# Spreading eight expert masks over 128 partitions: out of one SBUF partition each, or through DRAM

## The chip, the cores and the metric

The kernel runs on all eight cores of one Trainium2 chip. Each core takes one sequence of the batch of eight and works alone; nothing is exchanged. The metric is the device time in microseconds (us) of the slowest core; lower is better. Below, PE is TensorE, DVE is VectorE, ACT is ScalarE, POOL is GpSimd, and SP is SyncE, whose queue here only issues DMAs.

## The reference

For each sequence of 512 tokens with 128 features: a layer norm, attention with 16 heads of 8 features, a second norm, then a mixture of eight experts, of which the two with the largest gate count for a token.

```python
x = x + attn(_layernorm(x), ...)          # 16 heads, causal, plus its own residual
z = _layernorm(x)
gate = einsum('bsd,de->bse', z, W_gate)
kth = top_k(gate, 2)[0][..., -1:]
mask = softmax(where(gate >= kth, gate, -inf), axis=-1)   # [S, 8], two non-zero per token
h = relu(einsum('bsd,edh->bseh', z, W1) + b1)             # 8 experts, 512 hidden features
y = einsum('bseh,ehd->bsed', h, W2) + b2
x = x + (y * mask[..., None]).mean(axis=-2)               # mean over the experts
```

## The kernel before

**Work and order.** The tokens of a core lie in two halves of 256. Attention runs over eight stages (half, group of four heads), each with four slots, one for a head. Then come the experts. They are computed densely: every expert for every token, features on the 128 partitions and tokens along the free axis. Hidden features come in four chunks of 128. `SUMS` lists the 14 sums (expert, first token, tokens): sums 0 to 4 are experts 0 to 4 on half 0, sums 5 to 9 the same experts on half 1, sums 10 and 11 are experts 5 and 6 on all 512 tokens, sums 12 and 13 are expert 7 on half 0 and half 1. `CHUNKS` has four chunks for each sum, 56 in all, numbered n.

**A chunk.** `L1` n (PE, lines 1125 to 1127) is three matmuls of W1 with the second norm's output, in a high and a low part (`x2_hi`, `x2_lo`); `HID` n (ACT lines 757 and 761, or DVE lines 932 and 936 where n % 4 is 3) is the bias and the relu, out of PSUM; `HL` n (line 537, POOL, or DVE where n % 4 is 1) takes the low part of the hidden features; `L2` n (PE, lines 1143, 1144 and 1146) adds three matmuls into the bank of the sum. PE runs `L1` of chunk n + 10 right after `L2` of chunk n. There are four banks for `L1` and two for the sums.

**Closing a sum.** `CB` m (DVE, lines 951 and 955) multiplies the bank of sum m, plus its bias, by the expert's mask, and adds it to `y_sum`. Since features lie on the partitions and tokens along the free axis, the mask of an expert is one row of tokens that every partition needs. `CB` m waits for that row, and `L2` of sum m + 2 waits for `CB` m, which frees its bank (`sum_read`). Each engine works through its steps strictly in order, so whatever stands behind a waiting `CB` on DVE waits too.

**The masks of a half.** `GT` computes the gate, `GE` the softmax (ACT line 745, DVE lines 916 to 922). `MKT` (PE line 1108) turns the two 128 x 8 tiles of masks, so that `m_t` is 8 experts (partitions 0 to 7) by 256 tokens, and ACT line 749 copies them out of PSUM. SP (lines 571 to 583) then stores the 8 KB to a DRAM tensor `masks`, waits for that, and loads them back with two DMAs, in which each of 128 partitions reads the same rows: experts 0 and 1 into `junk`, experts 2 to 7 into the free part of `p` (`later_masks`).

```python
sp.wait_ge(m_t_ready, half + 1)
sp.dma_start(masks[:, cols], m_t[:, cols]).then_inc(masks_stored, 16)
sp.wait_ge(masks_stored, 16 * (half + 1))
```

A token row of a half is 256 float32, 1 KB, so that a half needs 8 x 128 rows of 1 KB, 1.05 MB, by either route.

**Positions.** The order of the steps on each engine is written out by hand in tables (`TENSOR_AT`, `SCALAR_BY` and others): for the experts, a step stands ahead of the named chunk's own step. On ACT `GE` of half 1 stands ahead of `HID` 22 and `MKT` of half 1 ahead of `HID` 28 (the table's 27 is a chunk of DVE). On PE `MKT` of half 1 stands ahead of `L2` 15. `X2L` (DVE line 894) computes `x2_lo` from `x2_t`, a copy in SBUF that ACT line 740 makes.

Of the kernel before, what the change touches and what calls it, by code (L numbers as in the profile page):

```python
# [106 lines left out]
TENSOR_AT = {("QS", 2): (0, 0), ("KS", 3): (0, 1), ("KP", 1): (0, 2), ("VP", 0): (0, 3), ("QP", 1): (0, 3), ("QS", 3): (1, 0),  # L110
# [7 lines left out]
VECTOR_AT = {("KP", 1): (0, 2), ("VP", 0): (0, 3), ("QP", 1): (0, 3), ("VP", 1): (1, 2), ("X1", 0, 0): (6, 0),
             ("X1", 0, 1): (6, 0), ("X1", 0, 2): (6, 0), ("X1", 0, 3): (6, 0), ("XN2", 0): (6, 3), ("X2L", 0): (6, 3),
             ("GT", 0): (7, 0), ("HID", 0): (7, 0), ("HID", 1): (7, 0), ("HID", 2): (7, 1), ("GE", 0): (7, 2), ("HID", 3): (7, 2),  # L120
             ("HID", 4): (7, 3), ("HID", 5): (7, 3)}
POOL_AT = {("XR", 0): (0, 0), ("XR", 1): (2, 0), ("X1", 0): (5, 3)}


MX_FIRST = (False, True)
NMT_AT = (3, 3)
NT_AT = (2, 2)
PV_AT = ((2, 3), (1, 2, 3, 3))
OC_AT = (0, 0)
Q2_AT = (2, 2)  # L130
NTV_AT = (1, 1)

MX_HEADS = [1, 1, 1, 1, 1, 1, 0, 2, 1, 1, 1, 1, 1, 1, 1, 1, 1, 1, 1, 1, 1, 1, 1, 1, 1, 1, 0, 0, 0, 0, 0, 0]

TENSOR_BY = {("NT", 7): 0, ("AT", 1): 2, ("WO", 1): 3, ("X2T", 1): 8, ("GT", 1): 10, ("MKT", 1): 15}
# [3 lines left out]
POOL_BY = {("X1", 1): 8}

W_HEADS = [(0, 0), (1, 2), (2, 3), (3, 0), (3, 3), (4, 0), (4, 1), (4, 3), (5, 1), (5, 2), (6, 0), (6, 3)]
W_CHUNKS = [19, 26, 28, 35]
W_ON = ["vector", "vector", "scalar", "scalar", "scalar", "vector", "scalar", "vector", "scalar", "vector", "scalar", "vector",
        "scalar", "scalar", "scalar", "scalar"]


def placed(table, at):

    return [(step[0],) + SPREADS[step[1]] if step[0] in ("KS", "QS") else step for step in table if table[step] == at]


# [17 lines left out]

def tensor_plan():  # L170

    plan = [("WARM", WARM), ("YT", 0), ("WARM", FILLER), ("KP", 0), ("QP", 0), ("WARM", FILLER)]
# [2 lines left out]
    for t, h, scores in slots():
        late = t // G
        before = (t - 1) // G
        parts = [("PV", t - 1, b) for b, at in enumerate(PV_AT[before]) if at == h] if t > 0 else []
        if h == NMT_AT[late] and t < LAST:
            plan.append(("NMT", t + 1))  # L180
        if h == NT_AT[late] and t > 1:
            plan.append(("NT", t - 2))
        if (t, h) == (0, 1):
            plan.append(("YT", 1))
        first = scores[:1] + [("ST", t, h, 0)] if MX_FIRST[late] and t + h > 0 else [("ST", t, h, 0)] + scores[:1]
        plan += first + parts[:1] + scores[1:]
        if late:
            plan.append(("ST", t, h, 1))
        plan += parts[1:] + placed(TENSOR_AT, (t, h))
# [8 lines left out]


def scalar_plan():  # L200

# [2 lines left out]
    for t, h, _ in slots():
        late = t // G
        if (t, h) == (0, 1):
            plan.append(("YT", 1))
        plan += [("EX", t, h, u) for u in range(len(units(STAGES[t][0])))]
        if h == OC_AT[late] and t > 1:
            plan.append(("OC", t - 2))  # L210
        if h == Q2_AT[late] and t < LAST:
            plan.append(("Q2", t + 1))
        plan += split(W_HEADS, 0, (t, h), "scalar") + placed(SCALAR_AT, (t, h))
    plan += [("OC", LAST - 1), ("MKT", 0), ("HID", FILL), ("OC", LAST)]
    for n in range(FILL + 1, NCH):
        plan += placed(SCALAR_BY, n)
        if HID_ON[n] == "scalar":
            plan.append(("HID", n))
        plan += split(W_CHUNKS, len(W_HEADS), n, "scalar")
    return by_heads(plan)  # L220


def vector_plan():
# [4 lines left out]
    for t, h, scores in slots():  # L228
        plan += scores
        if h == NTV_AT[t // G] and t > 1:  # L230
            plan.append(("NT", t - 2))
        plan += split(W_HEADS, 0, (t, h), "vector") + placed(VECTOR_AT, (t, h))
    plan += [("HL", n) for n in range(FILL - 1) if LO_ON[n] == "vector"] + [("NT", LAST - 1)]
    for n in range(FILL, NCH + LAG + 2):
        plan += placed(VECTOR_BY, n)
        plan += split(W_CHUNKS, len(W_HEADS), n, "vector")
        if n < NCH and HID_ON[n] == "vector":
            plan.append(("HID", n))
        if 0 <= n - 1 < NCH and LO_ON[n - 1] == "vector":
            plan.append(("HL", n - 1))  # L240
        done = n - LAG - 1
        if done >= 0 and done % C == C - 1:
            plan.append(("CB", done // C))
# [4 lines left out]
def pool_plan():

    plan = [("CONST",), ("LN1", 0), ("MASK",), ("LN1", 1), ("REST",)]  # L250
    for t, h, _ in slots():
        plan.append(("PM", t, h))
        plan += placed(POOL_AT, (t, h))
        if (t, h) in W_HEADS:
            plan.append(("W", W_HEADS.index((t, h))))
    for n in range(NCH):
        plan += placed(POOL_BY, n)
        if LO_ON[n] == "gpsimd":
            plan.append(("HL", n))
        if n in W_CHUNKS:  # L260
            plan.append(("W", len(W_HEADS) + W_CHUNKS.index(n)))
    return plan
# [924 lines left out]
```

## Time and profile before

| | us |
|---|---|
| time before, median of 3 runs (range) | 125.39 (125.23 to 125.95) |
| profiled execution, its own time | 125.36 |
| span of its slowest core (4) | 123.6 |
| spans of the eight cores | 120.2 to 123.6 |
| PE busy | 110.0 (89% of the span) |
| DVE busy | 99.4 (80%) |
| POOL busy | 89.8 (73%) |
| ACT busy | 79.0 (64%) |

The time is that of the whole execution; 1.8 us of it lie outside the span, which runs from the first to the last instruction. All times inside the trace are counted from the start of a core's span. Busy shares are averages over the whole span; what sets the end of a stretch has to be read from that stretch.

### The profile page before, as it was taken

What the parts mean: (1) busy time and instruction counts of PE and PEld (TensorE: products, weight loads), DVE (VectorE), ACT (ScalarE), POOL (GpSimd) and SP (SyncE); (2) the same over time, 40 slices, a digit from 0 to 9 for tenths busy, and PEclk for the clock granted to TensorE, in tenths of its full rate; (3) what the DMA queues carried; (4) which work ended last, traced back from release to release, by engine and by line L of the source; (5) the groups of instructions that cost most, each with busy time, mean ns of one, the idle gap of its engine ahead of it and who ended that gap; (6) DMA issues with size and microseconds to landing.
All of it is one profiled execution on the core that took longest, in us unless ns stands there. A gap on an engine that the chain in (4) does not pass through costs nothing.

```text
span 123.6 us, 2762 instructions; the slowest of 8 cores (120.2 to 123.6 us)
## 1 busy us (share of the span) xinstructions
PE 110.0 (89%) x847; PEld 91.7 (74%) x847; DVE 99.4 (80%) x299; ACT 79.0 (64%) x186; POOL 89.8 (73%) x115
## 2 busy tenths in 40 slices
PE   4879989999999699999799999889798499999971
PEld 4767779886877457756667889689797488988860
DVE  5596979777999487796887768999991699899981
ACT  2215658866967877687575577795799368976200
POOL 7399939788878566648426825979999599999800
PEclk9999999999999999999999999999999999999998
DMA  2530010134643516150150257000019900000002
GB/s 85 134 129 0 11 35 11 48 102 131 200 123 100 156 38 152 27 166 0 23 152 3 34 104 185 22 0 3 11 33 63 229 14 0 0 5 0 0 0 85
DMA packets 10429, 8.07 MB, mean 65 GB/s; under 512 B 1144, under 2 KB 9392, under 8 KB 10416
## 3 DMA queue, kind: packets, MB, share of 16 engines
q1 hardware_dynamic: 9984, 7.71, 25.3%
q10 hardware_dynamic: 432, 0.20, 0.6%
q8 instruction: 7, 0.11, 0.4%
q14 instruction: 6, 0.05, 0.2%
HBM read 6.84 MB, written 0.28 MB: 58 GB/s over the span
## 4 chain that ended last, share of the span: by engine, by line
PE 65%; DVE 10%; DMA 8%; issue 7%; ACT 6%; SPq 2%; POOL 1%; ACTq 0%
PE pv_ps L1074 8%; PE shared L1032 7%; PE st_ps L1057 6%; PE shared L1125 5%; DMA w_raw<-in_w_dram 5%; PE shared L1127 4%; PE shared L1126 4%; PE pv_ps L1143 3%; PE pv_ps L1146 3%; DMA early<-in_x_dram 3%; PE pv_ps L1144 3%; PE st_ps L1146 2%; PE st_ps L1144 2%; PE st_ps L1143 2%; PE shared L971 2%
## 5 line engine op out<-in xcount | busy, mean ns | idle before, releaser
L844 DVE CUSTOM_DVE_ANT_0 junk<-shared,mask 128x128 f32<-128x128 f32 (+1 forms) x64 | 28.8, 488 | 6.9 <-PE shared L1032 5.1
L719 ACT ACTIVATE p<-st_ps 128x384 f32<-128x384 f32 (+1 forms) x48 | 24.4, 528 | 6.7 <-PE st_ps L1057 6.4
L638 POOL TENSOR_SCALAR_AFFINE_SELECT p<-p 128x256 f32<-128x256 f32 x32 | 13.4, 428 | 12.7 <-ACT p L719 12.6
L644 POOL TENSOR_TENSOR w_lo<-w_raw,w_hi 128x512 fp32r<-128x512 f32 x16 | 20.7, 1295 | 1.8 <-ACT w_hi L731 1.4
L1032 PE MATMUL shared<-kz,q 128*128 128x128 f32 (+1 forms) x64 | 20.4, 369 | 0.7 <-DVE qn L844 0.5
L1057 PE MATMUL st_ps<-q,kz 128*128 128x256 f32 x96 | 19.1, 281 | 0.0
L1057 PEld LDWEIGHTS st_ps<-q,kz 128*128 128x128 f32 x96 | 15.7, 189 | 3.2 <-ACT p L719 1.2
L537 POOL TENSOR_TENSOR kz<-p,kz 128x256 fp32r<-128x256 f32 (+1 forms) x15 | 14.7, 995 | 2.8 <-DVE p L936 2.8
L1125 PE MATMUL shared<-x,w_lo 128*128 128x256 f32 (+1 forms) x44 | 14.0, 318 | 2.1 <-DVE p L936 1.5
L1032 PEld LDWEIGHTS shared<-kz,q 128*128 128x128 f32 x64 | 10.6, 189 | 5.2 <-issue 3.9
L757 ACT ACTIVATE kz<-shared,b_t 128x256 fp32r<-128x256 f32 (+1 forms) x17 | 8.6, 503 | 8.8 <-PE shared L1127 8.8
L1074 PE MATMUL pv_ps<-p,v_op 128*32 128x256 f32 (+1 forms) x192 | 13.0, 354 | 0.4 <-ACT o_sb L726 0.4
L1127 PE MATMUL shared<-x,w_hi 128*128 128x256 f32 (+1 forms) x44 | 13.0, 295 | 0.0
L1126 PE MATMUL shared<-x,w_hi 128*128 128x256 f32 (+1 forms) x44 | 13.0, 294 | 0.0
L537 POOL TENSOR_TENSOR kq<-p,q 128x256 fp32r<-128x256 f32 (+1 forms) x12 | 11.2, 954 | 1.7 <-DVE p L936 1.7
L537 POOL TENSOR_TENSOR kz<-early,kz 128x256 fp32r<-128x256 f32 x15 | 12.3, 841 | 0.0
L1125 PEld LDWEIGHTS shared<-x,w_lo 128*128 128x128 f32 x44 | 8.3, 188 | 3.6 <-DVE p L936 2.3
L955 DVE TENSOR_TENSOR attn<-attn,o_sb 128x256 f32<-128x256 f32 (+1 forms) x12 | 8.7, 727 | 0.4
L761 ACT ACTIVATE p<-shared,b_t 128x256 f32<-128x256 f32 (+1 forms) x17 | 9.0, 531 | 0.0
L1126 PEld LDWEIGHTS shared<-x,w_hi 128*128 128x128 f32 x44 | 8.3, 189 | 0.2
L982 PE MATMUL st_ps<-ident 128*128 128x128 f32 x34 | 7.0, 377 | 1.6 <-POOL ident L598 1.6
L1127 PEld LDWEIGHTS shared<-x,w_hi 128*128 128x128 f32 x44 | 8.3, 188 | 0.2
(143 smaller groups left out, 303.3 us busy)
## 6 DMA issues: line engine op xcount, KB each, us to landing
w_raw<-in_w_dram SPq DMA_DIRECT2D x8, 512.0 KB, 4.5
p<-masks SPq DMA_DIRECT2D x2, 768.0 KB, 9.1
kz<-x SPq DMA_DIRECT2D x24, 32.0 KB, 1.9
junk<-masks SPq DMA_DIRECT2D x2, 256.0 KB, 6.5
early<-in_x_dram SPq DMA_DIRECT2D x2, 128.0 KB, 3.2
out_dram<-xr SPq DMA_DIRECT2D x2, 128.0 KB, 1.9
wqkv_s<-in_wqkv_dram ACTq DMA_DIRECT2D x1, 192.0 KB, 3.1
wo_s<-in_wo_dram SPq DMA_DIRECT2D x1, 64.0 KB, 3.4
```

The lines of the kernel that those rows point to most:

```text
L537: engine.tensor_tensor(h_lo[n % RING][:, 0:tokens], hr[n % RING][:, 0:tokens], h_hi[n % RING][:, 0:tokens].bitcast(F32), ALU.subtract).the ...
L638: g.affine_select(out=v, in_=v, compare_op=ALU.is_ge, fill=0.0, base=0, pattern=[[0, 2], [1, P]], channel_multiplier=-1).then_inc(p_masked, 1)
L644: g.tensor_tensor(w_lo[:, n, part], w_raw[:, at % WRAW, part], w_hi[:, n, part].bitcast(F32), ALU.subtract).then_inc(w_lo_ready, 1)
L719: a.activation(p[:, s % 2, h, 4 * u:4 * u + w // P, :].rearrange("p b q -> p (b q)"), st_ps[:, n % 2, 0:w], ACT.Exp, scale=scale).then_inc ...
L761: a.activation(hr[n % RING][:, 0:tokens], l1_banks[L1_BANK[n]][:, 0:tokens], ACT.Relu, bias=b_t[:, e * C + c:e * C + c + 1]).then_inc(hidd ...
L844: last = v.tensor_tensor_reduce(out=junk[:, n % 2, at:at + w], in0=bank_of(step)[:, at:at + w], in1=mask[:, S - w:S], op0=ALU.add, op1=ALU ...
L1032: last = t.matmul(bank_of(step)[:, at:at + w], q1[:, g, i * P:(i + 1) * P], kz[:, g, h, 0:w], start=True, stop=True)
L1057: last = t.matmul(st_ps[:, n % 2, at:at + tiles * P], kz[:, g, h, j * P:(j + 1) * P], q2[:, s % 2, first:first + tiles * P], start=True, s ...
L1074: last = t.matmul(pv_ps[R * h:R * h + R, s % 2, first:first + tiles * P], v_op[:, j, HG * g + h, :], p[:, s % 2, h, 4 * u + at // P:4 * u ...
L1125: t.matmul(bank, w1_of(w_lo, e, c), x2_hi[:, cols], start=True, stop=False)
L1126: t.matmul(bank, w1_of(w_hi, e, c), x2_lo[:, cols], start=False, stop=False)
L1127: t.matmul(bank, w1_of(w_hi, e, c), x2_hi[:, cols], start=False, stop=True).then_inc(l1_filled, 1)
```

## The change

Three things change in what the chip does.

1. The masks' route. The DRAM tensor is gone. For each half, SP issues eight DMAs, one for each expert; each reads one partition of `m_t` (1 KB) 128 times and writes it to the 128 partitions of the mask's tile. The DMAs of half 1 stand behind those of half 0 on the same queue. There is a semaphore for each expert and half, and `CB` waits for its own.
2. `X2L` reads the PSUM bank of the transpose in place of `x2_t` in SBUF. The bank is then freed by `X2L` and no longer by ACT's copy.
3. The order of steps. The tables and loops are rewritten: each engine's step gets a place (a number: slots 0 to 31 of attention, then `SLOTS` + chunk), and `order` sorts the list. The lists that come out are the same, step for step, on DVE and POOL. On ACT, `GE` of half 1 moves from ahead of `HID` 22 to ahead of `HID` 20, and `MKT` of half 1 from ahead of `HID` 28 to ahead of `HID` 22. On PE, one `PV` (of stage 0) and one `MX` (of stage 3) that run during stage 1 change places.

```diff
-    masks = nc.dram_tensor("masks", [E, S], F32, kind="Internal").ap()
...
-        masks_stored = sem("masks_stored")
-        masks_loaded = [[sem(f"masks_loaded{half}{part}") for part in range(2)] for half in range(2)]
+        masks_loaded = [[sem(f"masks_loaded{half}{e}") for e in range(E)] for half in range(2)]
...
-                "X2T": (x2_t_ready, n + 1),
+                "X2T": (x2_lo_ready, n + 1),
...
                 sp.wait_ge(m_t_ready, half + 1)
-                sp.dma_start(masks[:, cols], m_t[:, cols]).then_inc(masks_stored, 16)
-                sp.wait_ge(masks_stored, 16 * (half + 1))
-                for part, (first, to) in enumerate(((0, junk), (2, later_masks))):
-                    if half == 0 and part == 1:
+                for e in range(E):
+                    if half == 0 and e == 2:
                         sp.wait_ge(o_copied, LAST + 1)
-                    count = 2 if part == 0 else E - 2
-                    source = masks[first:first + count, cols].rearrange("(a e) s -> a e s", a=1).broadcast_to([P, count, HALF])
-                    sp.dma_start(to[:, :, cols], source).then_inc(masks_loaded[half][part], 16)
+                    sp.dma_start(mb[e][:, cols], m_t[e:e + 1, cols].rearrange("a (b s) -> a b s", b=1).broadcast_to([1, P, HALF])).then_inc(masks_loaded[half][e], 16)
...
-                    v.tensor_tensor(x2_lo[:, cols], x2_t[:, cols], x2_hi[:, cols].bitcast(F32), ALU.subtract).then_inc(x2_lo_ready, 1)
+                    v.tensor_tensor(x2_lo[:, cols], bank_of(("X2T", half))[:, 0:HALF], x2_hi[:, cols].bitcast(F32),
+                                    ALU.subtract).then_inc(x2_lo_ready, 1)
...
-                        dve.wait_ge(masks_loaded[half][0 if e < 2 else 1], 16)
+                        dve.wait_ge(masks_loaded[half][e], 16)
...
-SCALAR_BY = {("AT", 1): 11, ("X2T", 1): 17, ("GE", 1): 22, ("MKT", 1): 27}
...
+              (SLOTS + 11.1, ("AT", 1)), (SLOTS + 17.1, ("X2T", 1)), (SLOTS + 20.1, ("GE", 1)), (SLOTS + 22.1, ("MKT", 1))]
+    rules += [(SLOTS + (n + 0.15 if n > FILL else 0.1), ("HID", n)) for n in range(FILL, NCH) if HID_ON[n] == "scalar"]
...
+def order(rules, moved):
+
+    placed = [(moved.get(step, at), n, step) for n, (at, step) in enumerate(rules)]
+    return [step for _, _, step in sorted(placed)]
```

## Rows read from the trace of the kernel before

**Rows 1.** Spans and granted TensorE clock of the cores.

```profile
core 2: 120.2 us, clock 0.986
...
core 4: 123.6 us, clock 0.997
...
core 6: 120.5 us, clock 0.997
```

**Rows 2.** Waits on core 4: engine, line waited for, us, times, longest.

```profile
PEld pv_ps L1143 <- DVE attn L951: 2.2, 1, 2.2
PE pv_ps L1143 <- DVE attn L951: 2.0, 1, 2.0
```

**Rows 3.** Line 951 (CB), core 4: duration ns, first and last start us.

```profile
L951 DVE SCALAR_TENSOR_TENSOR o_sb<-st_ps,b_t,p x5: 469/472/735, 84.3 to 118.2; 128x256 f32<-128x256 f32 x4, 128x512 f32<-128x512 f32 x1
L951 DVE SCALAR_TENSOR_TENSOR o_sb<-pv_ps,b_t,p x5: 467/473/751, 87.4 to 119.4; 128x256 f32<-128x256 f32 x4, 128x512 f32<-128x512 f32 x1
L951 DVE SCALAR_TENSOR_TENSOR attn<-st_ps,b_t,junk x1: 484/484/484, 75.5 to 75.5; 128x256 f32<-128x256 f32 x1
L951 DVE SCALAR_TENSOR_TENSOR o_sb<-pv_ps,b_t,junk x1: 470/470/470, 80.2 to 80.2; 128x256 f32<-128x256 f32 x1
```

**Rows 4.** Line 951, core 2: the first sum of half 1.

```profile
L951 DVE SCALAR_TENSOR_TENSOR attn<-pv_ps,b_t,junk x1: 468/468/468, 92.4 to 92.4; 128x256 f32<-128x256 f32 x1
```

**Rows 5.** DVE in order of time: start, us, instruction, idle before it.

```profile
59.00 1.06 DVE L894 TENSOR_TENSOR x<-x_t,x 128x256 fp32r<-128x256 f32 x1 [1.39 <-ACT x_t L740]
...
74.09 0.42 DVE L871 TENSOR_TENSOR x<-shared,xr 128x256 f32<-128x256 f32 x1 [0.54 <-PE shared L1091]
...
79.37 0.86 DVE L894 TENSOR_TENSOR x<-x_t,x 128x256 fp32r<-128x256 f32 x1
...
92.83 0.47 DVE L936 TENSOR_SCALAR p<-shared,b_t 128x256 f32<-128x256 f32 x1
96.84 0.48 DVE L951 SCALAR_TENSOR_TENSOR attn<-pv_ps,b_t,junk 128x256 f32<-128x256 f32 x1 [3.54 <-issue]
```

**Rows 6.** PE in order of time.

```profile
84.71 0.38 PE L1108 MATMUL shared<-ident,m_tok 128*8 128x128 f32 x2
...
87.55 0.38 PE L1125 MATMUL shared<-x,w_lo 128*128 128x256 f32 x1 [0.69 <-DVE p L936]
...
97.38 0.38 PE L1143 MATMUL pv_ps<-kz,w_lo 128*128 128x256 f32 x1 [1.99 <-DVE attn L951]
```

**Rows 7.** ACT in order of time.

```profile
82.76 0.23 ACT L745 ACTIVATE gexp<-gate 128x16 f32<-128x16 f32 x1
82.87 0.49 ACT L757 ACTIVATE q<-shared,b_t 128x256 fp32r<-128x256 f32 x1
...
87.80 0.36 ACT L749 ACTIVATE m_t<-shared 8x256 f32<-8x256 f32 x1
```

**Rows 8.** SP's queue in order of time.

```profile
66.72 0.30 SPq L575 DMA_DIRECT2D masks<-m_t  x1
...
88.18 0.29 SPq L575 DMA_DIRECT2D masks<-m_t  x1
89.49 0.36 SPq L583 DMA_DIRECT2D junk<-masks  x1
```

**Rows 9.** DMA issues: us from issue to landing, median.

```profile
kz<-x SPq DMA_DIRECT2D x24, 32.0 KB, 1.9
...
junk<-masks SPq DMA_DIRECT2D x2, 256.0 KB, 6.5
```

**Rows 10.** Stretches of core 4; the last columns: clock, DMA share, GB/s.

```profile
15.00:15.40 0.40, 0.40 (x5) 0.27 (x3) 0.40 (x3) 0.38 (x2) 0.40 (x1) 1.00 0.32 82
32.20:33.20 1.00, 1.00 (x10) 0.93 (x9) 1.00 (x5) 1.00 (x4) 0.83 (x2) 1.00 0.94 344
61.00:63.00 2.00, 2.00 (x20) 1.34 (x19) 1.56 (x5) 0.94 (x2) 0.00 (x0) 1.00 0.77 218
76.20:77.40 1.20, 1.20 (x12) 1.10 (x10) 1.06 (x2) 0.73 (x3) 1.20 (x3) 1.00 0.99 266
88.90:89.10 0.20, 0.20 (x4) 0.20 (x3) 0.20 (x1) 0.20 (x1) 0.20 (x1) 1.00 0.17 41
```

More of the change, by code:

```diff
@@ L118 @@
[L118 to L135, printed above, removed]
-SCALAR_BY = {("AT", 1): 11, ("X2T", 1): 17, ("GE", 1): 22, ("MKT", 1): 27}
-VECTOR_BY = {("NT", 7): 7, ("X1", 1, 0): 12, ("X1", 1, 1): 12, ("X1", 1, 2): 13, ("X1", 1, 3): 13, ("XN2", 1): 14,
-             ("X2L", 1): 17, ("GT", 1): 19, ("GE", 1): 20}
@@ L139 @@
[L139 to L149, printed above, removed]
 def direct(step):
@@ L162, in by_heads, with mx_slots @@
     return plan
-def split(places, first, at, engine):
-    return [("W", first + n) for n, place in enumerate(places) if place == at and W_ON[first + n] == engine]
+def order(rules, moved):
+    placed = [(moved.get(step, at), n, step) for n, (at, step) in enumerate(rules)]
+    return [step for _, _, step in sorted(placed)]
+MX_AHEAD = [1, 1, 1, 1, 1, 1, 0, 2, 1, 1, 1, 1, 1, 1, 1, 1, 1, 1, 1, 1, 1, 1, 1, 1, 1, 1]
+SLOTS = HG * len(STAGES)
+def mx_slots():
+    at, m = {}, HG + LEAD
+    for slot, heads in enumerate(MX_AHEAD):
+        for n, later in enumerate(range(m, m + heads)):
+            at.update({step: slot + 0.02 * n for step in mx(later)})
+        m += heads
+    return at
+MX_SLOT = mx_slots()
+W_PLACE = [0.7, 6.7, 11.7, 12.7, 15.7, 16.7, 17.7, 19.7, 21.7, 22.7, 24.7, 27.7] + [SLOTS + n + 0.45 for n in (19, 26, 28, 35)]
+W_ON = ["vector", "vector", "scalar", "scalar", "scalar", "vector", "scalar", "vector", "scalar", "vector", "scalar", "vector",
+        "scalar", "scalar", "scalar", "scalar"]
+TENSOR_MOVED = {}
+SCALAR_MOVED = {}
+VECTOR_MOVED = {}
+POOL_MOVED = {}
 def tensor_plan():
@@ L174, in tensor_plan @@
     plan += [("WARM", 4), ("NMT", 0)] + [step for m in range(HG, HG + LEAD) for step in mx(m)]
[L175 to L189, printed above, removed]
@@ L190, in tensor_plan @@
-    plan += [("NT", LAST - 1), ("L1", FILL)] + [("PV", LAST, b) for b in range(4)] + [("L1", n) for n in range(FILL + 1, LAG + 1)]
+    rules = [(-1.0 + 0.01 * n, step) for n, step in enumerate(plan)]
+    for slot in range(SLOTS):
+        t, h = divmod(slot, HG)
+        rules += [(slot + 0.5 + 0.2 * u, ("ST", t, h, u)) for u in range(len(units(STAGES[t][0])))]
+    rules += [(slot + (0.4 if slot >= HG * G else 0.55) + (0.25 if slot >= HG * G else 0.1) * step[3], step) for step, slot in MX_SLOT.items()]
@@ new lines, in tensor_plan @@
+    rules += [(HG * s - 1 + 0.1, ("NMT", s)) for s in range(1, len(STAGES))]
+    rules += [(HG * (s + 2) + 2 + 0.12, ("NT", s)) for s in range(LAST - 1)] + [(SLOTS, ("NT", LAST - 1)), (SLOTS + 0.4, ("NT", LAST))]
+    for s in range(LAST):
+        for b, h in enumerate((2, 3) if s < G else (1, 2, 3, 3)):
+            rules.append((HG * (s + 1) + h + (0.6 if b < 3 else 0.8), ("PV", s, b)))
+    rules += [(SLOTS + 0.05, ("L1", FILL))] + [(SLOTS + 0.1 + b * 0.01, ("PV", LAST, b)) for b in range(4)]
@@ new lines, in tensor_plan @@
+    rules += [(0.9, ("QS",) + SPREADS[2]), (1.05, ("YT", 1)), (1.9, ("KS",) + SPREADS[3]), (2.9, ("KP", 1)), (3.9, ("VP", 0)), (3.95, ("QP", 1)),
+              (4.9, ("QS",) + SPREADS[3]), (4.95, ("KS",) + SPREADS[4]), (5.9, ("QS",) + SPREADS[4]), (5.95, ("VP", 1)),
+              (9.9, ("KS",) + SPREADS[5]), (9.95, ("QS",) + SPREADS[5]), (11.9, ("KS",) + SPREADS[6]), (12.9, ("QS",) + SPREADS[6]),
+              (15.9, ("KS",) + SPREADS[7]), (16.9, ("B1T",)), (16.95, ("QS",) + SPREADS[7]), (23.9, ("AT", 0)), (24.9, ("WO", 0)),
+              (27.9, ("X2T", 0)), (28.9, ("GT", 0)), (28.91, ("L1", 0)), (28.92, ("L1", 1)), (28.93, ("L1", 2)), (30.9, ("L1", 3)),
+              (31.9, ("MKT", 0)), (31.91, ("L1", 4)), (31.92, ("L1", 5)), (SLOTS + 2.4, ("AT", 1)), (SLOTS + 3.4, ("WO", 1)),
+              (SLOTS + 8.4, ("X2T", 1)), (SLOTS + 10.4, ("GT", 1)), (SLOTS + 15.4, ("MKT", 1))]
@@ L191, in tensor_plan @@
+    rules += [(SLOTS + 0.2 + 0.01 * n, ("L1", n)) for n in range(FILL + 1, LAG + 1)]
     for n in range(NCH):
-        plan += placed(TENSOR_BY, n)
-        plan.append(("L2", n))
+        rules.append((SLOTS + n + 0.5, ("L2", n)))
         if n + LAG + 1 < NCH:
-            plan.append(("L1", n + LAG + 1))
-    plan += [("OT", 0), ("OT", 1)]
-    return plan
+            rules.append((SLOTS + n + 0.6, ("L1", n + LAG + 1)))
+    rules += [(SLOTS + NCH, ("OT", 0)), (SLOTS + NCH, ("OT", 1))]
+    return order(rules, TENSOR_MOVED)
@@ L203, in scalar_plan @@
     plan += [("KZ", 0, h) for h in range(1, KZ_SCALAR[0])] + spreads(2)[:1] + spreads(1) + [("Q2", 0)]
[L204 to L220, printed above, removed]
+    rules = [(-1.0 + 0.01 * n, step) for n, step in enumerate(plan)]
+    for slot in range(SLOTS):
+        t, h = divmod(slot, HG)
+        rules += [(slot + 0.5 + 0.05 * u, ("EX", t, h, u)) for u in range(len(units(STAGES[t][0])))]
+    rules += [(HG * (s + 2) + 0.6, ("OC", s)) for s in range(LAST - 1)] + [(HG * s - 2 + 0.65, ("Q2", s)) for s in range(1, len(STAGES))]
+    rules += [(0.9, ("QS",) + SPREADS[2]), (1.05, ("YT", 1)), (1.9, ("KS",) + SPREADS[3]), (1.95, ("KP", 1)), (3.9, ("QP", 1)),
+              (4.9, ("QS",) + SPREADS[3]), (4.92, ("KS",) + SPREADS[4]), (4.95, ("QS",) + SPREADS[4]),
+              (9.9, ("KS",) + SPREADS[5]), (9.95, ("QS",) + SPREADS[5]), (11.9, ("KS",) + SPREADS[6]), (12.9, ("QS",) + SPREADS[6]),
+              (15.9, ("KS",) + SPREADS[7]), (16.9, ("B1T",)), (17.9, ("QS",) + SPREADS[7]), (23.9, ("AT", 0)), (27.9, ("X2T", 0)),
+              (28.9, ("GE", 0)), (SLOTS, ("OC", LAST - 1)), (SLOTS + 0.01, ("MKT", 0)), (SLOTS + 0.2, ("OC", LAST)),
+              (SLOTS + 11.1, ("AT", 1)), (SLOTS + 17.1, ("X2T", 1)), (SLOTS + 20.1, ("GE", 1)), (SLOTS + 22.1, ("MKT", 1))]
+    rules += [(SLOTS + (n + 0.15 if n > FILL else 0.1), ("HID", n)) for n in range(FILL, NCH) if HID_ON[n] == "scalar"]
+    rules += [(W_PLACE[n], ("W", n)) for n in range(2 * WSPLITS) if W_ON[n] == "scalar"]
+    return by_heads(order(rules, SCALAR_MOVED))
 def vector_plan():
@@ L227, in vector_plan @@
     plan += [step for m in range(HG, HG + LEAD) for step in mx(m)]
[L228 to L243, printed above, removed]
@@ L244, in vector_plan @@
-    plan += [("OT", 0), ("OT", 1)]
-    return plan
-def pool_plan():
[L250 to L262, printed above, removed]
+    rules = [(-1.0 + 0.01 * n, step) for n, step in enumerate(plan)]
@@ new lines, in vector_plan @@
+    rules += [(slot + 0.5 + 0.005 * step[3], step) for step, slot in MX_SLOT.items()]
+    rules += [(HG * (s + 2) + 1 + 0.6, ("NT", s)) for s in range(LAST - 1)]
+    rules += [(2.9, ("KP", 1)), (3.9, ("VP", 0)), (3.95, ("QP", 1)), (6.9, ("VP", 1)), (24.9, ("X1", 0, 0)), (24.91, ("X1", 0, 1)),
+              (24.92, ("X1", 0, 2)), (24.93, ("X1", 0, 3)), (27.9, ("XN2", 0)), (27.95, ("X2L", 0)), (28.9, ("GT", 0)), (28.91, ("HID", 0)),
+              (28.92, ("HID", 1)), (29.9, ("HID", 2)), (30.9, ("GE", 0)), (30.91, ("HID", 3)), (31.9, ("HID", 4)), (31.91, ("HID", 5))]
@@ new lines, in vector_plan @@
+    rules += [(SLOTS + 0.01 * n, ("HL", n)) for n in range(FILL - 1) if LO_ON[n] == "vector"] + [(SLOTS + 0.1, ("NT", LAST - 1))]
+    rules += [(SLOTS + 7.1, ("NT", LAST)), (SLOTS + 12.1, ("X1", 1, 0)), (SLOTS + 12.11, ("X1", 1, 1)), (SLOTS + 13.1, ("X1", 1, 2)),
+              (SLOTS + 13.11, ("X1", 1, 3)), (SLOTS + 14.1, ("XN2", 1)), (SLOTS + 17.1, ("X2L", 1)), (SLOTS + 19.1, ("GT", 1)),
+              (SLOTS + 20.1, ("GE", 1))]
+    for n in range(FILL - 1, NCH):
+        if HID_ON[n] == "vector" and n >= FILL:
+            rules.append((SLOTS + n + 0.5, ("HID", n)))
+        if LO_ON[n] == "vector":
+            rules.append((SLOTS + n + 1.6, ("HL", n)))
@@ new lines, in vector_plan @@
+    rules += [(W_PLACE[n], ("W", n)) for n in range(2 * WSPLITS) if W_ON[n] == "vector"]
+    rules += [(SLOTS + C * n + C + LAG + 0.7, ("CB", n)) for n in range(len(SUMS))]
+    rules += [(SLOTS + 2 * NCH, ("OT", 0)), (SLOTS + 2 * NCH, ("OT", 1))]
+    return order(rules, VECTOR_MOVED)
+def pool_plan():
+    rules = [(-1.0 + 0.01 * n, step) for n, step in enumerate([("CONST",), ("LN1", 0), ("MASK",), ("LN1", 1), ("REST",)])]
+    rules += [(slot + 0.5, ("PM",) + divmod(slot, HG)) for slot in range(SLOTS)]
+    rules += [(0.6, ("XR", 0)), (8.6, ("XR", 1)), (23.6, ("X1", 0)), (SLOTS + 8.1, ("X1", 1))]
+    rules += [(W_PLACE[n] + (0 if W_PLACE[n] < SLOTS else 0.3), ("W", n)) for n in range(2 * WSPLITS)]
+    rules += [(SLOTS + n + 0.5, ("HL", n)) for n in range(NCH) if LO_ON[n] == "gpsimd"]
+    return order(rules, POOL_MOVED)
```

10 lines of the change are left out of this document (removed), and 4 rows, old and new, of the table TENSOR_AT.

## The prediction

> **What bounds the kernel now.** I read the spans of the cores first, then the waits, then DVE, PE, ACT and SP in order of time between 60 and 100 us, and last the DMA issues and a few short stretches of DMA traffic.
>
> The spans fall into two classes: cores 2 and 6 at 120.2 and 120.5 us, the others up to 123.6 us [rows 1]. The waits name one place where the slow ones lose time: on core 4, PE stands 2.0 us at line 1143 for DVE's line 951 [rows 2]. In order of time this is `CB` 5, the first sum of half 1. DVE has finished the instruction ahead of it at 92.83 + 0.47 = 93.3 us and then sits idle for 3.54 us until 96.84 [rows 5]. The releaser says "issue", but `CB` 5 also waits for the mask of expert 0 on half 1, which SP asked for only at 89.49 us, and such a load lands 6.5 us after its issue in the median [rows 8, 9]. `L2` of sum 7 needs the bank that `CB` 5 frees and starts at 97.38 [rows 6]. On core 2 the same `CB` 5 runs at 92.4 us [rows 4], without the wait. So the masks of half 1 come late, and that is worth 2 us of PE on the slowest core. For the rest of the expert phase PE is nearly full.
>
> **The order of steps.** On ACT, `MKT` of half 1 ran at 87.80 us although PE had turned the masks at 84.71 + 0.38 = 85.1 [rows 6, 7]. Ahead of `HID` 22 it can run at about 85.2 to 85.5, so 2.6 us earlier. What pays: `GE` ahead of `HID` 20 has to wait for the gate, which lets it run at 82.76 as now [rows 7]; `HID` 20, 21 and 22 then follow it, and `HID` 22 waits for PE's transposes too and ends near 86.3, where it now starts at 82.87. `L1` 26 needs its bank, now at about 86.0. PE loses 0.3 us there and stands 0.69 us before the next `L1` for DVE anyway [rows 6], which takes it up. Cost 0; if that cover were gone, 0.3 us. The exchange of one `PV` and one `MX` moves 0.3 to 0.4 us of PE work by one place where PE is full either way: 0, at most 0.4.
>
> **The low part out of PSUM.** Line 894, both inputs in SBUF, took 1.06 and 0.86 us; line 871, the same operation and size with one input in PSUM, took 0.42 [rows 5]. So DVE gains 0.6 us in half 0 and 0.4 in half 1. The second lies on the chain (DVE releases PE at 83.5), so -0.4 us, bounded by 0 and -1.0. The bank of the transpose is held some 0.4 us longer; its next users are `NT` 5, whose DVE part waits for more than that, and `MKT` 1, five us later. Cost 0.
>
> **The route of the masks.** Removed: the store, and the wait for it, 89.49 - 88.18 = 1.3 us ahead of each half's loads [rows 8]. Issue: eight DMAs in place of two, 0.3 to 0.6 us each on a queue that has nothing else to do until the output. Hidden, unless the transfers are quick, and even then 16 issues fit.
>
> The transfer itself is what the trace does not show: sixteen DMA engines that all read one 1 KB row of one SBUF partition, 128 times. Its price r for an expert and a half (131 kB) is bounded from both sides. Below: the masks' loads from DRAM ran at 266 GB/s at 99% share [rows 10], so 131 / 266 = 0.5 us. Above: if the row's side of SBUF serves one request after another, all engines together are as fast as one alone. One engine's pace comes from the two weight loads. With runs of 2 KB (W1, at 32.2 us) a kB costs an engine 0.94 x 16 / 344 = 43.7 ns, 89.5 ns a run; with runs of 512 bytes (W2, at 61 us) 0.77 x 16 / 218 = 56.5 ns, 28.9 ns a run [rows 10]. The difference, 60.6 ns for 1.536 kB, is 39.5 ns a kB (38.9 to 40 within the rounding of the shares); the rest of a run, about 9 ns, can lie beside other engines' runs. So r = 131 x 39 ns = 5.1 us, and 5.7 us if nothing overlaps (43.7 ns).
>
> Which end? Two sets of rows read few partitions of SBUF with runs of 1 KB. The copies of 32 partitions (15.0 us) cost 0.32 x 16 / 82 = 62 ns a kB, the store of the masks out of 8 partitions (88.9 us) 0.17 x 16 / 41 = 66 ns, the masks' load out of DRAM at full flow 0.99 x 16 / 266 = 60 ns [rows 10]. The differences are small and the last digits rounded, but the narrow store has only eight runs in all, and they still take longer than those of a full flow. With 128 runs on one row, always sixteen at once, there is nothing to spread over. I take the upper end, r = 5.1 us. This is the choice on which everything hangs.
>
> The Trainium skill, "SBUF — State Buffer", section "Door 1: The DMA port swizzle", says that four neighbouring partitions share one DMA port and that a transfer confined to them got 27.6 GB/s. By its 27.2 GB/s a port, an estimate of r is 4.8 us, and the sum below would give 151 us. No row here shows a read of one partition alone.
>
> **The sum.** The first DMA of half 0 is issued when the store was, at 66.7 us [rows 8]. The 32 KB copies landed 1.9 us after their issue in the median [rows 9], some 0.3 of it data, so fixed 1.6: the stream starts at 68.3, and mask number i of the sixteen (half 0 first) lands at 68.3 + 5.1 i.
> - Half 0: experts 0 to 4 at 73.4, 78.5, 83.6, 88.7 and 93.8. Their `CB`s now run at 75.5, 80.2, 84.3, 87.4 and about 90.2 [rows 3]. The first three are met; the others are late by 1 and 4 us.
> - Half 1, expert 0: mask 9, at 68.3 + 45.9 = 114.2, where `CB` 5 could run at 93.3. DVE stands 21 us there, with the `HID`s and `HL`s behind it, and PE after it. That `m_t` was ready at 85.5 does not help, as half 0 is still on the queue until 109.
> - After that a mask comes every 5.1 us. PE's remaining work is what it did from 97.4 to 119.4, 22 us, in 36 us; the two sums of 512 tokens take about 5.5 us each, still hidden. The last mask, number 16, lands at 68.3 + 81.6 = 149.9.
> - The tail: from the last line 951 to the end of the span, 123.6 - 119.4 = 4.2 us [rows 1, 3]. Span 154.1; with the 1.8 us outside it, 156 us. The two small gains are lost in the wait.
>
> The profiled execution took 125.36 us, the median is 125.39, so nothing is to be corrected.
>
> **The rivals.**
> - *The masks are in time and the change wins.* If several engines can read one row at once, r is anything under 2.8 us: then mask 9 lands by 68.3 + 9 x 2.8 = 93.5, and from 3.2 us upward the change is slower than before. PE's 2.0 us and the 0.4 of the low part come off: 123.6 - 2.4 + 1.8 = 123.0 us. For it: cores 2 and 6 already show a span near 120.4 without the wait [rows 1, 4]. Against it: the crowding above. Chance 0.20.
> - *Part of the stall.* r between 2.8 and 4.3 us, reads limited by something wider than one engine. At 3.2 it is a draw, at 4.3 the last mask lands at 137.1, so 143 us. Chance 0.10 (0.04 within 0.5% of before).
> - *The clock falls in the long wait.* As the forecast, but PE, idle at 100 to 114 us, comes back at 1.2 GHz of its 2.4: its 22 us of work become 44, from 114.2 to 158, with 4.2 and 1.8 behind it 164 us. All stretches of the rows were granted 1.00, also right after the 2 us wait. Chance 0.07.
> - *One engine carries an expert's whole DMA.* The repeated dimension might not be spread. Then 60 ns a kB, r = 7.8 us, last mask at 193, time 199 us. Chance 0.03; the copies of 32 rows from SBUF show no such thing. The Trainium skill's page "DMA: Bandwidth & Descriptors", section "Rules for kernel authors", has a repeated outer dimension of 128 spread over all sixteen, as a multiple of 16.
>
> **How the numbers follow.** The forecast itself has 0.60, with its own range 149 (r = 4.7) to 166 (r = 5.7, 68.3 + 91.2 + 6.0 = 165.5). With the clock's case that is 0.67, with the partial stall 0.77; to leave out no more than 2 in 10 the range has to reach down to the winning case: 122.5 to 166. Half a per cent (0.6 us) is about what a measurement of this kernel can tell from no change. Faster by more: the first rival, 0.20. Within: 0.04. Slower: 0.76.
>
> **What would show it.** In the profile of the changed kernel: the mask DMAs' landing times grow down the queue, one every r; DVE's idle time before the fourth to thirteenth line 951; DMA share near 1 at about 26 GB/s from 68 to 150 us; PE waiting at line 1143 behind DVE; line 894 at 0.4 us; `m_t` of half 1 near 85.3. The prediction is wrong if a mask lands less than 3 us after the one ahead of it: then the price of one row is not what I take it for.

## The result and the profile after

The changed kernel takes 146.17 us (median, 145.66 to 147.55), the kernel before on the same chip 125.5 us; the ratio is 1.164, with a 95% interval of 1.157 to 1.171. The forecast was 156.0 us in a range of 122.5 to 166, with 0.76 on slower. The direction holds, and so does the wait that makes the time: PE behind `CB`, and `CB` behind a stream of masks that is too slow. The size of the loss, forecast at 30.6 us, is 20.7. Each run further below was timed beside the kernel before on its own chip, and its ratio compares only executions in which neither die ran at a lower clock than the other, so it need not be the quotient of two medians given here.

First the spans and clocks of the cores, where [rows 1] had 120.2 to 123.6 us:

```profile
core 2: 144.2 us, clock 0.939
...
core 4: 144.8 us, clock 0.919
...
core 6: 144.1 us, clock 0.929
```

The two classes of [rows 1] are gone: every core now waits for the same thing. It is seen in the waits of core 4, against PE's 2.0 us in [rows 2]:

```profile
DVE attn L913 <- issue: 15.5, 1, 15.5
...
PE pv_ps L1105 <- DVE attn L913: 13.9, 1, 13.9
```

The same on DVE in order of time, with the idle times ahead of a `CB` (now line 913), where [rows 5] had one of 3.54 us. `X2L` (now line 855) stands ahead of them:

```profile
58.66 0.42 DVE L855 TENSOR_TENSOR x<-shared,x 128x256 fp32r<-128x256 f32 x1 [1.39 <-ACT x_t L701]
...
78.43 0.41 DVE L855 TENSOR_TENSOR x<-shared,x 128x256 fp32r<-128x256 f32 x1
...
87.28 0.48 DVE L913 SCALAR_TENSOR_TENSOR o_sb<-pv_ps,b_t,p 128x256 f32<-128x256 f32 x1 [0.92 <-issue]
...
92.40 0.48 DVE L913 SCALAR_TENSOR_TENSOR o_sb<-st_ps,b_t,p 128x256 f32<-128x256 f32 x1 [2.50 <-PE pv_ps L1108]
...
110.46 0.48 DVE L913 SCALAR_TENSOR_TENSOR attn<-pv_ps,b_t,junk 128x256 f32<-128x256 f32 x1 [15.49 <-issue]
...
115.49 0.48 DVE L913 SCALAR_TENSOR_TENSOR o_sb<-st_ps,b_t,junk 128x256 f32<-128x256 f32 x1 [3.42 <-PE pv_ps L1108]
...
120.51 0.48 DVE L913 SCALAR_TENSOR_TENSOR o_sb<-pv_ps,b_t,p 128x256 f32<-128x256 f32 x1 [2.96 <-PE st_ps L1108]
...
137.02 0.75 DVE L913 SCALAR_TENSOR_TENSOR o_sb<-pv_ps,b_t,p 128x512 f32<-128x512 f32 x1 [1.89 <-DMA p<-m_t]
...
140.39 0.48 DVE L913 SCALAR_TENSOR_TENSOR o_sb<-pv_ps,b_t,p 128x256 f32<-128x256 f32 x1 [0.81 <-PE pv_ps L1108]
```

Read the starts and not the releasers' names: 87.28 and 92.40 lie 5.1 us apart, 110.46, 115.49 and 120.51 lie 5.0 us apart. `CB`s that waited for PE would come at the pace of PE's work, some 3.1 us for a sum of 256 tokens as in [rows 3] (84.3, then 87.4). A wait for two semaphores is put down to one of them; the even spacing says which it was. The landings confirm it: a mask is complete when the last of the sixteen engines has written its share, and in this trace that was at 87.2, 92.3, 110.4, 115.4 and 120.4 us, each time within 0.1 us ahead of the `CB`.

The beat comes from the queue. SP in order of time, against [rows 8], with the number of DMAs at the end:

```profile
65.77 1.20 SPq L544 DMA_DIRECT2D junk<-m_t  x2
68.74 24.73 SPq L544 DMA_DIRECT2D p<-m_t  x6
93.52 9.89 SPq L544 DMA_DIRECT2D junk<-m_t  x2
103.45 24.78 SPq L544 DMA_DIRECT2D p<-m_t  x6
```

`m_t` of half 1 was there at 84 us, but its first DMA left at 93.5: the queue takes a new DMA only every 5.0 us (from 93.52 to 103.45 for two), the beat of the `CB`s. From issue to landing it is 16.3 us in the median, against 6.5 in [rows 9].

```profile
p<-m_t SPq DMA_DIRECT2D x12, 128.0 KB, 16.3
```

And four stretches of core 4, as in [rows 10]; the last three columns are the granted clock, the DMA share and GB/s:

```profile
68.00:78.00 10.00, 9.28 (x85) 8.65 (x74) 7.68 (x22) 6.88 (x19) 5.72 (x8) 1.00 0.81 26
...
84.00:88.00 4.00, 3.54 (x28) 3.15 (x27) 3.05 (x6) 3.97 (x11) 3.73 (x6) 1.00 0.80 42
...
102.00:106.00 4.00, 0.00 (x0) 0.00 (x0) 0.00 (x0) 0.00 (x0) 0.00 (x0) 0.50 0.68 46
118.00:122.00 4.00, 3.61 (x21) 2.84 (x20) 1.45 (x4) 3.23 (x6) 2.88 (x3) 1.00 0.63 49
```

From 68 to 78 us the engines are busy for 81% of the time and move 26 GB/s. A kB costs an engine 0.81 x 16 / 26 = 498 ns, where it cost 60 in [rows 10]: most of that busy time must be waiting. The forecast had the share near 1 at this flow. Three times the flow rises to 42 to 49 GB/s for a few us. This was not forecast, and the experiments explain it.

### The profile page after: what moved, and what is told of

It is laid out like the page before. It is cut to its first block, busy times and chain, and to the rows that moved or that the text cites. A ratio compares the mean times of both kernels' runs of the same rounds, so it can differ in the third digit from the quotient of the medians.

```text
span 144.8 us, 2772 instructions; the slowest of 8 cores (141.4 to 144.8 us)
## 1 busy us (share of the span) xinstructions
PE 114.0 (79%) x847; PEld 94.0 (65%) x847; DVE 96.3 (66%) x299; ACT 79.0 (55%) x186; POOL 88.2 (61%) x115
## 4 chain that ended last, share of the span: by engine, by line
SPq 38%; PE 31%; DMA 17%; ACT 6%; DVE 3%; issue 3%; POOL 1%; DVEq 0%; ACTq 0%
SPq L544 36%; DMA p<-m_t 11%; PE pv_ps L1036 7%; PE shared L994 6%; PE st_ps L1019 5%; DMA w_raw<-in_w_dram 3%; DMA early<-in_x_dram 2%; SPq L526 2%; PE shared L961 2%; PE shared L933 2%; ACT kz L651 2%; ACT p L680 1%; PE shared L1003 1%; PE shared L976 1%; PE shared L979 1%
## 5 line engine op out<-in xcount | busy, mean ns | idle before, releaser
L605 POOL TENSOR_TENSOR w_lo<-w_raw,w_hi 128x512 fp32r<-128x512 f32 x16 | 20.7, 1291 | 1.7 <-ACT w_hi L692 1.5
L502 POOL TENSOR_TENSOR kq<-p,q 128x256 fp32r<-128x256 f32 (+1 forms) x12 | 11.3, 956 | 15.5 <-DVE p L898 15.5
L1105 PE MATMUL pv_ps<-kz,w_lo 128*128 128x256 f32 x20 | 6.8, 340 | 16.4 <-DVE attn L913 13.9
L502 POOL TENSOR_TENSOR kz<-p,kz 128x256 fp32r<-128x256 f32 (+1 forms) x15 | 13.8, 934 | 7.7 <-DVE p L898 7.7
L1087 PE MATMUL shared<-x,w_lo 128*128 128x256 f32 (+1 forms) x44 | 14.8, 336 | 3.7 <-DVE p L898 3.0
L1105 PEld LDWEIGHTS pv_ps<-kz,w_lo 128*128 128x128 f32 x20 | 4.4, 221 | 17.4 <-DVE attn L913 14.1
L1088 PE MATMUL shared<-x,w_hi 128*128 128x256 f32 (+1 forms) x44 | 13.3, 301 | 0.0
L1089 PE MATMUL shared<-x,w_hi 128*128 128x256 f32 (+1 forms) x44 | 13.2, 301 | 0.0
L502 POOL TENSOR_TENSOR kz<-early,kz 128x256 fp32r<-128x256 f32 x15 | 11.6, 793 | 2.4 <-DVE early L898 2.4
L913 DVE SCALAR_TENSOR_TENSOR attn<-pv_ps,b_t,junk 128x256 f32<-128x256 f32 x1 | 0.5, 483 | 15.5 <-issue 15.5
## 6 DMA issues: line engine op xcount, KB each, us to landing
p<-m_t SPq DMA_DIRECT2D x12, 128.0 KB, 16.3
```

What stands on the lines that cost most here:

```text
L502: engine.tensor_tensor(h_lo[n % RING][:, 0:tokens], hr[n % RING][:, 0:tokens], h_hi[n % RING][:, 0:tokens].bitcast(F32), ALU.subtract).the ...
L605: g.tensor_tensor(w_lo[:, n, part], w_raw[:, at % WRAW, part], w_hi[:, n, part].bitcast(F32), ALU.subtract).then_inc(w_lo_ready, 1)
L1087: t.matmul(bank, w1_of(w_lo, e, c), x2_hi[:, cols], start=True, stop=False)
L1088: t.matmul(bank, w1_of(w_hi, e, c), x2_lo[:, cols], start=False, stop=False)
L1089: t.matmul(bank, w1_of(w_hi, e, c), x2_hi[:, cols], start=False, stop=True).then_inc(l1_filled, 1)
```

## The experiments

Two theories were left by the trace. By the first, what passes 26 GB/s is one port on SBUF's side, and experts 0 to 3 lie behind one port, 4 to 7 behind another. By the second, it is the DMA or the row: sixteen engines on one row are slow whatever its neighbours are. Beside them stood the question of what the two small edits do.

**The route alone.** The kernel before with the new DMAs and nothing else.

```diff
-                sp.dma_start(masks[:, cols], m_t[:, cols]).then_inc(masks_stored, 16)
...
+                for e in range(E):
...
+                    sp.dma_start(mb[e][:, cols], m_t[e:e + 1, cols]...broadcast_to([1, P, HALF])).then_inc(masks_loaded[half][e], 16)
```

> The kernel before with the masks' route alone changed: eight DMAs a half out of one partition each, order of steps and low part as before. If the route makes the whole loss, 146 to 149 us: the stream of sixteen masks starts at the same 67 us and takes the same 70 us, and the later MKT of half 1 (88 us) does not matter, since the queue is busy with half 0 until about 103. If the earlier place of MKT or the low part out of PSUM had a share in the loss, this kernel is clearly below 146; if they gained something in the stall, it is above.

Measured: 148.54 us, ratio 1.179 (1.160 to 1.197). The route makes the whole loss. The interval overlaps that of the full change, so this run does not tell whether the other two edits still gain something under the stall.

**Everything but the route.** The changed kernel with the store and the two loads from DRAM put back.

```diff
-                for e in range(E):
...
+                sp.dma_start(masks[:, cols], m_t[:, cols]).then_inc(masks_stored, 16)
+                sp.wait_ge(masks_stored, 16 * (half + 1))
```

> The changed kernel with the masks' old route: stored to DRAM, loaded with two DMAs, while the earlier GE and MKT and the low part out of PSUM stay. Theory (the route alone loses, the rest gains): the load of half 1 is issued near 87 and lands by 94 us, DVE's wait ahead of CB 5 shrinks from 3.5 us to under 1, time 122.8 to 123.8 us. Rival (the earlier ACT steps cost what they give, or another wait follows): 125 to 126 us.

Measured: 123.26 us, ratio 0.982 (0.976 to 0.988). ACT copies `m_t` at 85.78 us on the slowest core, SP asks for the load at 88.05, and `CB` 5 follows without an idle time. ACT and DVE of that run in order of time; the first row carries the price of the earlier `GE`:

```profile
83.41 0.21 ACT L712 ACTIVATE gexp<-gate 128x16 f32<-128x16 f32 x1 [1.55 <-DVE gate L876]
...
85.78 0.37 ACT L716 ACTIVATE m_t<-shared 8x256 f32<-8x256 f32 x1 [0.70 <-PE shared L1076]
...
93.89 0.47 DVE L919 SCALAR_TENSOR_TENSOR attn<-pv_ps,b_t,junk 128x256 f32<-128x256 f32 x1
```

ACT stands 1.55 and 0.70 us for the two moved steps, and PE is not seen to lose by it: from 80 to 100 us it waits twice for DVE ahead of an `L1`, 0.33 us each, where the kernel before waited 0.50 and 0.69 us (the latter in [rows 6]).

**The two small edits apart.**

```diff
-                    v.tensor_tensor(x2_lo[:, cols], x2_t[:, cols], x2_hi[:, cols].bitcast(F32), ALU.subtract)
+                    v.tensor_tensor(x2_lo[:, cols], bank_of(("X2T", half))[:, 0:HALF], x2_hi[:, cols].bitcast(F32), ALU.subtract)
```

> The kernel before with the low part of the second norm's output taken from PSUM and nothing else changed. Theory (0.4 us of DVE on the chain come off): 125.0 us, a ratio of 0.997; line 894's instruction at 0.42 us in place of 0.86 and 1.06. Rival (the masks' late load sets CB 5 whatever comes before, so the gain is lost there): ratio 1.000.

Measured: ratio 0.995 (0.991 to 0.9995). The instruction takes 0.42 and 0.41 us. The theory's 0.997 and the rival's 1.000 are too close for the interval to tell apart with certainty; it favours a small gain.

```diff
-SCALAR_BY = {("AT", 1): 11, ("X2T", 1): 17, ("GE", 1): 22, ("MKT", 1): 27}
+SCALAR_BY = {("AT", 1): 11, ("X2T", 1): 17, ("GE", 1): 20, ("MKT", 1): 22}
```

> The kernel before with GE of half 1 ahead of HID 20 and MKT of half 1 ahead of HID 22 on ACT, and nothing else changed. Theory: the store of the masks leaves near 85.8 in place of 88.2 us, the load lands by 94.5, DVE's wait ahead of CB 5 falls from 3.5 to about 1 us and PE's 2.0 us are gone: 123.5 us, a ratio of 0.985. Rival (the earlier steps hold up HID 20 to 22 and PE by as much): ratio 1.000.

Measured: ratio 0.985 (0.980 to 0.989), as expected. `CB` 5 follows the instruction ahead of it without idle time. The two ratios multiply to 0.980, and the kernel with both measured 0.982: within the intervals they add up, and leave nothing for the exchange of `PV` and `MX`, which neither of the two has.

**Neighbours on the queue at different ports.**

```diff
-                for e in range(E):
-                    if half == 0 and e == 2:
+                for e in (0, 4, 1, 5, 2, 6, 3, 7):
+                    if half == 0 and e == 4:
```

> The changed kernel with the eight DMAs of a half issued in the order 0, 4, 1, 5, 2, 6, 3, 7. Theory (experts 0 to 3 share one port of SBUF, 4 to 7 another, and a port passes about 27 GB/s): neighbours on the queue now use different ports, GB/s over 68 to 90 us rises from 26 to about 50, a mask comes every 2.5 us, mask 9 lands near 91 us, ahead of CB 5, time 123 to 125 us. Rival (one DMA at a time, whatever its row: the sixteen engines finish one before the next): 26 GB/s as before, 145 to 147 us.

Measured: 129.09 us, ratio 1.028 (1.017 to 1.038). The flow doubled, from 26 to 53 GB/s, as the stretch of 78 to 88 us shows:

```profile
78.00:88.00 10.00, 9.01 (x72) 8.21 (x71) 9.76 (x24) 6.71 (x19) 9.02 (x12) 1.00 0.79 53
```

So it is neither that one DMA runs at a time nor that sixteen engines on one row are slow whatever its neighbours are. The time is 4 to 6 us above what the theory had. DVE in order of time, the two longest of four waits for a mask:

```profile
90.47 0.48 DVE L913 SCALAR_TENSOR_TENSOR o_sb<-pv_ps,b_t,p 128x256 f32<-128x256 f32 x1 [1.63 <-PE st_ps L1108]
...
100.17 0.48 DVE L913 SCALAR_TENSOR_TENSOR o_sb<-st_ps,b_t,junk 128x256 f32<-128x256 f32 x1 [2.20 <-PE pv_ps L1108]
```

These are `CB` 3 and `CB` 6; their masks landed at 90.4 and 100.1 us. The masks of experts 1 to 3 are now every second one on the queue, so that they still come 5 us apart, while experts 5 to 7 pass long ahead of their need. The expectation looked only at expert 0 of half 1.

**The same order, the rows moved behind one port.** Experts 4 to 7 on partitions 32 to 35. For that the transposes and ACT's copy handle 64 rows in place of 8, and DVE writes the scaled masks in two instructions.

```diff
-        m_tok = sb("m_tok", [P, T, E])
-        m_t = sb("m_t", [E, S])
+        m_tok = sb("m_tok", [P, T, 64])
+        m_t = sb("m_t", [64, S])
...
-                    sp.dma_start(mb[e][:, cols], m_t[e:e + 1, cols]...
+                    sp.dma_start(mb[e][:, cols], m_t[(e % 4 + 32 * (e // 4)):(e % 4 + 32 * (e // 4)) + 1, cols]...
```

> As the interleaved order (0, 4, 1, 5, 2, 6, 3, 7), but experts 4 to 7 lie on partitions 32 to 35 in place of 4 to 7. Theory of ports, with the port map of the Trainium skill, 'SBUF — State Buffer', section 'Door 1: The DMA port swizzle' (partitions 0 to 3 and 32 to 35 share a port): the interleaving gains nothing now, GB/s stays near 27, time 145 to 154 us, since the three changes of port are gone too. Rival (what counts is that the rows lie four or more partitions apart): as the interleaved order before, 53 GB/s and 129 us.

Measured: 162.26 us, ratio 1.280 (1.273 to 1.288). The flow is 27 GB/s again, and in no 10 us of the stream does it rise above 29:

```profile
70.00:80.00 10.00, 9.25 (x76) 8.67 (x74) 7.60 (x20) 7.62 (x21) 5.67 (x9) 1.00 0.82 27
80.00:90.00 10.00, 7.06 (x43) 6.48 (x41) 3.42 (x15) 3.71 (x12) 4.66 (x6) 0.77 0.81 29
90.00:100.00 10.00, 5.61 (x25) 5.19 (x24) 2.03 (x5) 4.73 (x13) 4.08 (x5) 0.54 0.82 27
```

This pair of runs settles it. The DMAs, their order and their sizes are the same; the partitions of four rows differ, and the flow halves. (The wider transposes and copy are not the reason: the run with a port for each expert, below, has them too and is fast.) Rows 0 to 3 and 32 to 35 share one bottleneck of some 27 GB/s, and rows 4 to 7 lie behind another. By the Trainium skill, "SBUF — State Buffer", section "Door 1: The DMA port swizzle", partitions 0 to 3 and 32 to 35 belong to one port and 4 to 7 to another, at 27.2 GB/s a port. The traces agree with that part of the map and, with 26 to 29 GB/s in a stretch, with the figure. The time came out above my 145 to 154 us: the early experts 1, 2 and 3 each wait behind an expert that is not needed yet, so their `CB`s come 9.9 us apart, and when the stream ends at 145.4 us `CB`s 9 to 13, with the long sums of experts 5 and 6, are still to come. In the long waits PE's clock falls too, as the rows above show.

**The order of need.**

```diff
+            early_ones = [(half, e) for half in range(2) for e in range(EARLY)]
+            for half, e in early_ones + [(half, e) for half in range(2) for e in range(EARLY, E)]:
```

> The changed kernel with its sixteen DMAs in the order of need: experts 0 to 4 of half 0, experts 0 to 4 of half 1, then 5 to 7 of both. Theory (the stream as a whole sets the end): mask 6 is the one that CB 5 needs and lands near 94 us, so the 15.5 us wait there goes, but the last mask lands at 137 us as before, and the waits come back at the sums of experts 5 to 7; time 143 to 147 us. Rival (the long wait at CB 5 is itself the loss, and what comes later can be made up): 130 to 135 us.

Measured: 149.06 us, ratio 1.176 (1.167 to 1.185), no better than the order of the change (1.164, 1.157 to 1.171). DVE in order of time, the last four `CB`s:

```profile
134.69 0.75 DVE L912 SCALAR_TENSOR_TENSOR o_sb<-st_ps,b_t,p 128x512 f32<-128x512 f32 x1 [16.11 <-DMA p<-m_t]
139.71 0.75 DVE L912 SCALAR_TENSOR_TENSOR o_sb<-pv_ps,b_t,p 128x512 f32<-128x512 f32 x1 [2.43 <-DMA p<-m_t]
141.32 0.48 DVE L912 SCALAR_TENSOR_TENSOR o_sb<-st_ps,b_t,p 128x256 f32<-128x256 f32 x1
143.49 0.48 DVE L912 SCALAR_TENSOR_TENSOR o_sb<-pv_ps,b_t,p 128x256 f32<-128x256 f32 x1 [1.22 <-PE pv_ps L1107]
```

The 15.5 us at `CB` 5 are gone, and 16.1 us stand at `CB` 10. Between these two orders it is the length of the stream that sets the end, and the order chooses where the wait is seen. The size was 2 us above the upper end of what I had expected.

**A port for each expert.** Expert e on partition 4e: `m_tok` gets 32 columns of which every fourth is used, and the transposes and ACT's copy handle 32 rows in place of 8.

```diff
+        m_tok = sb("m_tok", [P, T, 32])
+        m_t = sb("m_t", [32, S])
...
+                    v.scalar_tensor_tensor(out=m_tok[:, tiles, 0:32:4], in0=gsel[:, tiles, :], scalar=1.0 / E,
...
+                    sp.dma_start(mb[e][:, cols], m_t[4 * e:4 * e + 1, cols]...
```

> The changed kernel with expert e on partition 4e in place of e (the gate's output has 32 columns, 24 of them zero, and PE turns 128 x 32 tiles; ACT copies 32 partitions), the DMAs in the old order. Theory of ports: eight experts, eight ports, so neighbours on the queue never share one; at least the 50 GB/s of two ports, more if engines run further apart; time 122.8 to 124.5 us. Rival (the row or the DMA is the limit, not the port): 26 GB/s, 145 to 147 us.

Measured: 123.83 us, ratio 0.986 (0.976 to 0.996), as expected. The flow from 78 to 88 us:

```profile
78.00:88.00 10.00, 8.98 (x68) 8.20 (x69) 9.73 (x25) 7.18 (x21) 8.74 (x11) 1.00 0.78 64
```

So the route that the change chose works, from other partitions. But 64 GB/s, and 56 in the next 10 us, are far from eight times 26, and little above the 53 to 56 that two ports in turn gave. The likely reason, which was not tried by itself, is that each engine takes the DMAs one after the other, and several rows are read at once only as far as the engines run apart.

**The version that beats both.** Both kernels that do were timed again beside each other.

> The same kernel as in the run dram_early, timed in five rounds beside spread_rows_b on one chip, for the version that beats both kernels. Theory: with the masks in time by either route the two are equal, ratio 0.980 to 0.984 of before. Rival (the SBUF route's longer occupied DMA queue, or its extra 24 columns, costs something): spread_rows_b slower by 0.5% or more.

> The same kernel as in the run spread_rows, beside dram_early_b on one chip. Theory: equal to dram_early_b within 0.5%, ratio 0.980 to 0.984 of before. Rival: slower by 0.5% or more.

Measured: 0.979 (0.976 to 0.982) with the masks through DRAM, 0.976 (0.971 to 0.980) with a port for each expert; 123.12 and 122.91 us. They are equal within their intervals, both a little better than the 0.980 to 0.984 expected, and both beat the kernel before by about 2%.

## Why the prediction was right, and where it was off

**The masks' late load in the kernel before: right.** It was put at 2.0 us of PE. The order alone, which only brings that load forward, gave 1.5% (1.9 us of 125).

**The order of steps: right.** Cost forecast 0; ACT's two waits of 1.55 and 0.70 us are not seen on the path, as the order alone gained what the earlier masks were worth.

**The low part: size right, place half right.** Line 855 took 0.42 and 0.41 us as line 871 did. The forecast said that its gain is lost in the wait. It is not quite: the 0.6 us of half 0 lie ahead of the masks, so the stream starts earlier by them.

**The choice of the upper end for r: right in size, and it decided, but in part by luck.** In a stretch behind one port a mask lands every 5.0 us (72.9, 77.9 and 82.9; 110.4, 115.4 and 120.4); the forecast was 5.1. The reason given was that the row's side serves one request after another, so that all engines are as fast as one. What the runs show is wider than a row: rows 0 to 3 and 32 to 35 share the bottleneck. The 5.1 us came from a line through the two weight loads, out of DRAM. By that line a kB in runs of 1 KB takes some 48 ns, while the rows with such runs showed 60 to 66, so "as fast as one engine" could as well have been 7.8 us, the figure that the forecast gave its last rival. And the differences between 60, 62 and 66 ns, on which the choice rested, are too small to decide it. That one engine's pace by this line and the port's come out alike is not explained by any run. The estimate of 4.8 us that stood beside the sum, worked out from the 27.2 GB/s a port of the Trainium skill, "SBUF — State Buffer", section "Door 1: The DMA port swizzle", lies 0.2 us under the measured 5.0.

**The sum, term by term.** Forecast of the span 154.1, measured 144.8 (146.58 us for the profiled execution, 1.8 outside the span as before), so 9.3 us to find:
- The start of the stream. First issue at 65.77 in place of 66.72: 0.9 us, of which 0.6 is the low part of half 0 and 0.34 this execution (59.00 in [rows 5], 58.66 after). Mask 1 took longer from issue to landing than the forecast had, 7.1 us in place of 6.7, and landed at 72.9 in place of 73.4: 0.5 us.
- The pace. 14 masks more, up to number 15, at 5.0 in place of 5.1 us: 1.4 us.
- The changes of port. **This is the step that failed**: the sum took sixteen masks strictly one after the other, "As half 0 is still on the queue until 109". By that, mask 15 would be complete at 72.9 + 14 x 5.0 = 142.9; it was at 136.8, and `CB` 11, which waits for it, runs at 137.02: 6.1 us. Half 0 was through at 105.1. At the three places where the queue passes from one group of four to the other, the flow is 42 to 49 GB/s, and the last mask of the group is complete early: number 4 came 4.3 us after number 3, number 8 came 3.1 us after number 7, number 12 came 1.1 us after number 11. Engines that are ahead already read at the next port: the first of them had its share of mask 9 landed at 100.7 us, before mask 7 was complete (102.1). With all rows behind one port (the rows moved to partitions 32 to 35) masks 1 to 15 came 4.8 to 5.0 us apart throughout, and the gain is gone.
- The tail. The forecast had the last `CB` wait for mask 16 and 4.2 us behind it, 9.3 us after mask 15; it was 144.8 - 136.8 = 8.0. Mask 16 was complete 1.2 us after mask 15, and the last wait for a mask was that of `CB` 11, whose bank the last four `L2`s need. 1.3 us.

Together 0.5 + 1.4 + 6.1 + 1.3 = 9.3 us.

**The rivals.** That the masks are in time (0.20) fell with the result; its own number, 123.0 us, came true where the masks are in time: 123.26 through DRAM and 122.91 from a port for each expert. The partial stall did not come for this kernel; the interleaved order comes nearest to it, with a mask every 2.5 us on average. By the threshold that I gave, 2.8 us, it should have won, and it was 3% slower, because the masks of experts 1 to 3 came out of turn: the threshold holds only if the masks come in the order of need. The one engine's DMA fell: a mask came every 5.0 us and not every 7.8. The falling clock came, but cost little, see below.

## What to carry

What a read out of SBUF costs depended here on which partitions its rows lie on: rows 0 to 3, each read 128 times, together gave 26 GB/s with all sixteen engines on them, and moving the rows four partitions apart was worth as much as another route. When a stream of transfers is too long, look at its length first: the order of need moved the wait and not the end (149.06 against 146.17 us). A worse order does cost: where each urgent mask stood behind one that was not yet needed, the time was 162.26 us, although the stream ended only 7 us later. So check every member of the stream against its own deadline, not only the first late one. Where waits name different engines but come at an even beat, the beat tells the cause.
